# A batched graph network with an on-chip eigensolver: another order of the Householder step, and eigenvectors from the pivots that the last bisection round leaves

## The chip, the cores and the metric

One Trainium2 chip, 8 NeuronCores, float32 throughout except for a few bf16 products. Each core runs the same program on 16 of the 128 graphs; nothing is exchanged between cores, and each core computes the same eigendecomposition for itself. The metric is the device time of the slowest core in microseconds (us), lower is better. Durations below are of one profiled execution on its slowest core, core 4.

## The reference

The input is x (128 graphs, 120 nodes, 512 features) and one 120x120 adjacency matrix `adj` for all graphs.

```python
# layer 0, on h = relu(layernorm(x))
degv = A.sum(0) + A.sum(1) - diagonal(A)
Ln   = dinv[:, None] * (diag(degv) - A) * dinv[None, :]
_, U = jnp.linalg.eigh(Ln)                     # 120x120, once
agg  = einsum('vn,bvd->bnd', U, features)
out  = relu(agg @ W1 + b1) @ W2 + b2
# a non-local block on out (convolutions over the nodes, softmax over 256 positions), z = its result + out
x    = x + einsum('nv,bvd->bnd', U, z) + z
# layer 1, on h = relu(layernorm(x)): z_l = h W_lang^T, z_g = h W_grav^T, v = h W_V^T;
# K = gate * rowstochastic(relu(cosine of z_l)) + (1-gate) * rowstochastic(exp(-distance of z_g / 2 sigma^2))
x    = x + (K v) W_O^T
```

The eigenvectors U of the one 120x120 matrix have to be there before the first graph can go through layer 0, so the kernel computes them first, on chip.

## The kernel before

The program runs in four blocks, one after the other, each ending in a barrier of all engines.

1. The normalised Laplacian is built (up to about 8.8 us), and SyncE issues the loads of all inputs (the block ends at 28.6 us).
2. The Householder loop: `STEPS` = 118 steps that make the matrix tridiagonal, and that update the product of the reflections, `qt`, beside it. Partition by partition all 120 rows hold the same copy of the current row, `rowx[j % 2]`, so that every lane computes the scalars of the step for itself. In step j, with `rest` = columns j+1 to 119:
   - VectorE (DVE) takes the sum of squares of the row (L336, read out by a second instruction) and picks the lane's own entry (L338); ScalarE (ACT) takes the root (L279); DVE makes `nbeta` (L355), the reflection's column `vcols` (L360), the two pivots `ab` and `off` (L362, L364) and the reciprocals of both in one instruction (L366).
   - TensorE (PE) makes y, the matrix times the row (L252), and p, the matrix times the reflection's column (L256), each replicated over the partitions; r for `qt` (L261); then it copies the matrix into its PSUM bank by a product with the identity (L264) and adds two rank-one products of `u_row` and `vn_row` (L268, L269). ACT copies the bank back into `mat` (L293). The matrix in the bank is so made anew in every step. Between these stand products of 128x256 on an idle tile (L58) that keep PE busy.
   - DVE closes the step: the dot product `vy` of y and the row (L370, with its read-out), five small instructions (L373 to L382), of which L382 (`nh`) waits for L376, the next row (L387, which waits for ACT's scaled copy of y, L287, and for L378) and `u_row` (L390, which waits for L382).
   - GpSimd (POOL) makes `alpha`, `xcol`, v0, `vcn` and the update of `qt` (L215 to L232).
   Every engine's stream is an order written out by hand, and a wait (`wait_ge`) stands ahead of each instruction that reads what another one wrote, on the same engine too.
3. The search. After a short setting up (362.8 to 369.5 us), 3 rounds (`ROUNDS + 1`) find the eigenvalues: each computes, for 60 rows folded from both ends and for 16 or 24 shifts a lane, the pivots `table[:, i, :]` of the shifted matrix, one row after the other (L636 reciprocal, L641 product, two groups in turn). After the 59 rows DVE marks the negative pivots (L651), PE sums them over lanes (L501, L504), and DVE chooses the new intervals; it waits for PE there (L658). With the eigenvalue known (L683), DVE runs the two single pivot recurrences (top down and bottom up) over 119 rows, L719 and L722, two of each a row, then finds the position where both meet, and makes the vectors by scans (L729 to L775, `REFINE` = 2). PE transposes z, turns it back by `qt`, and a sign is chosen (L777 to L827).
   Beside DVE, PE and ACT do *side work* in this block: five weight parts (`prep.pe`, `prep.act`: 0 and 1 the products W^T W of two weights, 2 the transpose of the output weight, 3 the folded value weights, 4 small ones), and for each of the 16 graphs the layernorm, the transposes of it and its product with W1 (`front.*`). A graph needs, in order: the statistics (ACT sum, POOL, ACT square, POOL chain of four, L1035 to L1052), the relu (ACT L1057), four transposes (PE L1071), a copy (ACT L1062), the product (PE L1077), a copy (ACT L1065). `GRAPHS_OF` and `PREP_OF` deal them out to four sections: ahead of the negative pivots' sums of rounds 0, 1 and 2, and the last one beside the single pivot recurrences. PE's stream is in order, so the sums of a round stand behind the side work of its section.
4. The graphs themselves, layer 0 and layer 1 in a software pipeline (570 us to the end). The change does not touch it.

## Time and profile before

| | us |
|---|---|
| median of 2 runs (range) | 912.95 (910.94 to 914.96) |
| the profiled execution, its own time | 914.65 |
| its span, slowest core (core 4) | 912.5 |
| spans of the eight cores | 903.5 to 912.5 |
| engine busy on core 4: PE / DVE / ACT / POOL | 759.1 / 706.1 / 336.8 / 207.9 |
| Householder loop (34.3 to 360.5) | 326.2 |
| three rounds (369.5 to 492.7) | 123.2 |
| single pivots and vectors (493.5 to 561.8) | 68.3 |
| block 4 (570 to 912.5) | 342.5 |

Read it so: the span is the time from the first to the last instruction on a core, and the device time of the same execution lies 2.15 us above it. The stages follow one another, so a microsecond on the chain of one stage is a microsecond of the total. The shares of busy time are means over stages with different limits.

### The profile page before, as it was taken

How to read it: one execution, taken by the hardware profiler on the slowest of the kernel's cores; microseconds unless marked ns; L12 is line 12 of the kernel's file. 1: busy time of each engine (PE TensorE's matmuls, PEld its weight loads, DVE VectorE, ACT ScalarE, POOL GpSimd, SP SyncE). 2: the span in 40 equal slices, each digit the busy share in tenths (PEclk: the TensorE clock that was granted, in tenths of full speed). 3: DMA queues.
4: the chain of work that ended last, by engine and by line, in shares of the span. 5: the costliest groups of instructions: out<-in, count | busy, mean ns of one | idle time of the engine just before them, and what ended most of it. 6: DMA issues, size and time to landing. Idle time of an engine off the chain costs nothing. (4 is left out here: it accounts for less than half of the span.)

```text
span 912.5 us, 15842 instructions; the slowest of 8 cores (903.5 to 912.5 us)
## 1 busy us (share of the span) xinstructions
PE 759.1 (83%) x3886; PEld 531.9 (58%) x3886; DVE 706.1 (77%) x4874; ACT 336.8 (37%) x1057; POOL 207.9 (23%) x712
## 2 busy tenths in 40 slices
PE   0699999999999998547554866888999999999887
PEld 0476666667677776335342334445775777577575
DVE  1589999999999998999999998466367547636615
ACT  0244444444444444143350142235324333333331
POOL 0145555555444444111220011000000000000000
PEclk9869999999999999757555975798999999999999
DMA  8300000000000000012000000300000200200101
GB/s 166 100 2 1 2 3 1 2 2 1 2 3 1 2 2 2 3 44 93 0 1 0 1 0 1 87 1 0 1 0 1 87 1 1 86 1 1 39 5 44
DMA packets 11222, 18.08 MB, mean 20 GB/s; under 512 B 2441, under 2 KB 3075, under 8 KB 11131
## 3 DMA queue, kind: packets, MB, share of 16 engines
q1 hardware_dynamic: 11131, 17.07, 7.1%
q8 instruction: 32, 0.52, 0.3%
q14 instruction: 59, 0.48, 0.2%
HBM read 13.14 MB, written 3.93 MB: 19 GB/s over the span
## 5 line engine op out<-in xcount | busy, mean ns | idle before, releaser
L58 PE MATMUL hh_warm<-idle 128*128 128x256 bf16 x610 | 112.3, 286 | 22.0 <-DVE junk L308 22.0
L58 PEld LDWEIGHTS hh_warm<-idle 128*128 128x128 bf16 x610 | 52.3, 102 | 40.0 <-DVE junk L308 22.3
L641 DVE SCALAR_TENSOR_TENSOR pivot_table<-q_inv,fold_noff,pivot_table 120x12 f32<-120x12 f32 (+1 forms) x354 | 68.7, 236 | 0.0
L287 ACT ACTIVATE y_scaled<-hh_y,off_and_ab_inv 120x119 f32<-120x119 f32 (+58 forms) x118 | 36.8, 311 | 74.3 <-DVE junk_y L370 74.3
L268 PE MATMUL hh_matrix<-u_row,vn_row 1*120 1x120 f32 x236 | 56.6, 320 | 7.7 <-DVE u_row L390 4.9
L1379 POOL TENSOR_TENSOR rs<-ve,half_power 120x1 f32<-120x1 f32 x16 | 8.8, 548 | 227.8 <-DVE ve L1719 227.8
L636 DVE RECIPROCAL q_inv<-pivot_table 120x12 f32<-120x12 f32 (+1 forms) x354 | 59.6, 209 | 0.1
L279 ACT ACTIVATE hh_c_norm<-hh_c_s,half_power 120x1 f32<-120x1 f32 x118 | 34.8, 295 | 61.6 <-DVE junk L336 61.6
L252 PE MATMUL hh_y<-mat_a,hh_c_xcol 120*120 120x120 f32 x236 | 55.9, 320 | 1.2 <-POOL hh_c_xcol L223 1.2
L268 PEld LDWEIGHTS hh_matrix<-u_row,vn_row 1*120 1x120 f32 x236 | 34.3, 183 | 38.6 <-DVE u_row L390 38.6
L215 POOL TENSOR_TENSOR qt<-qt,q_add 120x120 f32<-120x120 f32 x118 | 52.9, 448 | 15.5 <-ACT q_add L297 9.2
L1077 PE MATMUL front_y<-w,front_ht 128*120 128x128 f32 x128 | 32.9, 439 | 18.7 <-ACT front_ht L1062 18.7
L252 PEld LDWEIGHTS hh_y<-mat_a,hh_c_xcol 120*120 120x120 f32 x236 | 34.9, 187 | 19.2 <-ACT mat_a L293 10.7
L264 PE MATMUL hh_matrix<-mat_a,ident 120*120 120x120 f32 x236 | 45.4, 275 | 0.0
L269 PE MATMUL hh_matrix<-vn_row,u_row 1*120 1x120 f32 x236 | 44.9, 270 | 0.0
L1077 PEld LDWEIGHTS front_y<-w,front_ht 128*120 128x120 f32 x128 | 28.0, 316 | 24.4 <-ACT front_ht L1062 24.4
L297 ACT ACTIVATE q_add<-hh_r,hh_c_vcn 120x120 f32<-120x120 f32 x118 | 42.0, 356 | 0.2
L293 ACT ACTIVATE mat_a<-hh_matrix 120x118 f32<-120x118 f32 (+58 forms) x118 | 26.0, 221 | 41.7 <-PE hh_matrix L269 41.7
L1583 ACT ACTIVATE prob<-bank,nmax 128x256 f32<-128x256 f32 x64 | 29.5, 473 | 27.5 <-DVE nmax L1691 27.5
L221 POOL TENSOR_TENSOR hh_c_alpha<-row_even,nudges 120x1 f32<-120x1 f32 x59 | 22.0, 372 | 64.9 <-DVE row_even L387 35.5
L1615 ACT ACTIVATE z_t<-bank 128x480 f32<-128x480 f32 x32 | 18.0, 577 | 48.7 <-PE bank L1499 24.1
L1188 PE MATMUL w_t<-wo_full_t,raw 128*128 128x512 f32 x64 | 31.6, 639 | 4.8 <-ACT wvo_hi L1212 2.8
(459 smaller groups left out, 2207.6 us busy)
## 6 DMA issues: line engine op xcount, KB each, us to landing
front_x<-in_x SPq DMA_DIRECT2D x1, 3840.0 KB, 25.1
x<-in_x SPq DMA_DIRECT2D x16, 240.0 KB, 4.6
out<-x SPq DMA_DIRECT2D x16, 240.0 KB, 2.5
raw<-in_L_gnn_W_lang SPq DMA_DIRECT2D x1, 1024.0 KB, 7.0
raw<-in_L_gnn_W_grav SPq DMA_DIRECT2D x1, 1024.0 KB, 5.4
raw<-in_L_gnn_W_O SPq DMA_DIRECT2D x1, 1024.0 KB, 5.1
raw<-in_L_gnn_W_V SPq DMA_DIRECT2D x1, 1024.0 KB, 7.5
w<-in_L_gnn_W SPq DMA_DIRECT2D x2, 256.0 KB, 25.9
```

What stands on the lines that cost most here:

```text
L58: nc.tensor.matmul(bank[:, 0:WARM_COLUMNS], idle[:, 0:P], idle[:, 0:WARM_COLUMNS], start=True, stop=True)
L215: G.tensor_tensor(qt[:, :], qt[:, :], q_add[:, :], ALU.subtract).then_inc(hh["qt"], 1)
L252: nc.tensor.matmul(ps_y[0:N, 0:N], c["xcol"][:, 0:1].to_broadcast([N, N]), mat[:, 0:N], start=True, stop=True).then_inc(hh["y"], 1)
L264: nc.tensor.matmul(ps_m[0:N, 0:N], ident[0:N, 0:N], mat[:, 0:N], start=True, stop=False)
L268: nc.tensor.matmul(ps_m[0:N, 0:N], vn_row[:, :], u_row[:, 0:N], start=False, stop=False)
L269: nc.tensor.matmul(ps_m[0:N, 0:N], u_row[:, :], vn_row[:, 0:N], start=False, stop=True).then_inc(hh["upd"], 1)
L279: A(c["norm"][:, :], c["s2"][:, :], ACT.Sqrt, bias=keep.half_power[0:N, 4:5]).then_inc(hh["norm"], 1)
L287: A(ys[:, rest], ps_y[0:N, rest], ACT.Copy, scale=pair_inv[:, 0:1]).then_inc(hh["ys"], 1)
L297: A(q_add[:, :], ps_r[0:N, 0:N], ACT.Copy, scale=c["vcn"][:, 0:1]).then_inc(hh["qm"], 1)
L636: V.reciprocal(qinv[g][:, 0:per], table[:, i - 1, part[g]]).then_inc(s_inv[g], 1)
L641: V.scalar_tensor_tensor(table[:, i, part[g]], qinv[g][:, 0:per], fold_e2[:, i - 1:i], table[:, i, part[g]], ALU.mult, ALU.add).then_inc(s ...
L1077: last = nc.tensor.matmul(front.yb[0:N, 0:HID], htf[:, c, :], w1[:, c, :], start=(c == 0), stop=(c == DC - 1))
```

## The change

Five things are changed at once.

- The Householder step. The matrix stays in its PSUM bank, with the opposite sign: one product with minus the identity ahead of the loop, and then two rank-one products a step are added to what is there; the product with the identity goes. The first of the two (`p_row` by the row) can run ahead of `u_row`; idle products stand after r (2), between the two (2) and after the second (3). PE's y is made from `xunit`, the row divided by its norm (a new POOL instruction), so DVE's next row (`nxt`) reads y straight from PSUM, without ACT's scaled copy. The tridiagonal matrix comes out scaled and is unscaled by five instructions after the loop.
- DVE's order in the step: `ab` and `off` in one instruction, then the reciprocal of `ab`, which waits for it, then `shares`, which waits for the reciprocal; after `vy` the gain, which waits for the read-out, `vyh`, which waits for the gain, the next row, `twice_k` for the first lane, and `u_row`, which waits for `twice_k`.
- The eigenvectors. The two single pivot recurrences and the choice of the meeting position go. From the table of the last round each lane picks the pivots of the shift next to its eigenvalue (a product over 60x24 elements and a reduction), four small products on PE bring both halves together, and five solves of a two-sided factorization make the vector.
- The side work goes into three sections instead of four, 6, 6 and 4 graphs, with weight parts 2, 3 and 4 all in the last.
- Within the side work, the transposes of graph g+1 are issued behind the product of g, ACT's relu of g+1 and statistics of g+2 behind the copy of g, and the folding of the value weights (part 3) subtracts from the bank that holds the product, instead of making the product twice.

The diff, cut to its core:

```diff
-GRAPHS_OF = [range(0, 3), range(3, 6), range(6, 11), range(11, B)]
-PREP_OF = [(0,), (1,), (2,), (3, 4)]
+SIDE_OF = [[("weight", 0)] + [("graph", g) for g in range(0, 6)],
+           [("weight", 1)] + [("graph", g) for g in range(6, 12)],
+           [("weight", 2), ("weight", 3), ("weight", 4)] + [("graph", g) for g in range(12, B)]]
+SCALED_BY = [7, 13, B]
+WARM_Q, WARM_EARLY, WARM_LATE = 2, 2, 3
...
+                pool.wait_ge(hh["inv"], n)
+                pool.wait_ge(hh["xcol"], n)
+                G.tensor_tensor(c["xunit"][:, :], c["xcol"][:, :], inv_row[:, j:j + 1], ALU.mult).then_inc(hh["xunit"], 1)
...
-                nc.tensor.matmul(ps_m[0:N, 0:N], ident[0:N, 0:N], mat[:, 0:N], start=True, stop=False)
-                warm(2)
+                warm(WARM_Q)
+                pe.wait_ge(hh["v0"], n)
+                pe.wait_ge(hh["p_row"], n)
+                nc.tensor.matmul(ps_m[0:N, 0:N], p_row[:, :], v_row, start=False, stop=False, skip_group_check=True)
+                warm(WARM_EARLY)
                 pe.wait_ge(hh["u"], n)
-                pe.wait_ge(hh["vn"], n)
-                nc.tensor.matmul(ps_m[0:N, 0:N], vn_row[:, :], u_row[:, 0:N], start=False, stop=False)
-                nc.tensor.matmul(ps_m[0:N, 0:N], u_row[:, :], vn_row[:, 0:N], start=False, stop=True).then_inc(hh["upd"], 1)
-                warm(3)
+                nc.tensor.matmul(ps_m[0:N, 0:N], v_row, u_row[:, :], start=False, stop=True, skip_group_check=True)\
+                    .then_inc(hh["upd"], 1)
+                warm(WARM_LATE)
...
-                act.wait_ge(hh["vy"], n)
-                A(ys[:, rest], ps_y[0:N, rest], ACT.Copy, scale=pair_inv[:, 0:1]).then_inc(hh["ys"], 1)
-                A(vn_row[:, rest], rowx[j % 2][0:1, rest], ACT.Copy, scale=pair_inv[0:1, 1:2]).then_inc(hh["vn"], 1)
+                act.wait_ge(hh["rcp"], n)
+                act.wait_ge(hh["p"], n)
+                A(p_row[:, rest], ps_p[0:1, rest], ACT.Copy, scale=c["iab"][0:1, 0:1]).then_inc(hh["p_row"], 1)
...
-                V.scalar_tensor_tensor(ab, c["alpha"][:, :], c["nbeta"][:, 0:1], c["s2m"][:, :],
-                                       ALU.mult, ALU.add)
-                V.tensor_tensor(off, c["turn"][:, :], c["nbeta"][:, :], ALU.mult).then_inc(hh["off"], 1)
-                dve.wait_ge(hh["off"], n)
-                V.reciprocal(pair_inv[:, :], pivot_pair[:, :, j]).then_inc(hh["rcp"], 1)
+                V.scalar_tensor_tensor(ab_and_off, parts[:, 0:2], nbeta, parts[:, 2:4], ALU.mult, ALU.add)\
+                    .then_inc(hh["ab"], 1)
+                dve.wait_ge(hh["ab"], n)
+                V.reciprocal(c["iab"][:, :], ab).then_inc(hh["rcp"], 1)
+                dve.wait_ge(hh["rcp"], n)
+                V.tensor_scalar(shares[:, :], facts[:, 2:4], c["iab"][:, 0:1], -1.0, ALU.mult, ALU.mult)\
+                    .then_inc(hh["shares"], 1)
...
+                V.tensor_tensor(c["gain"][:, :], c["vy"][:, :], c["iab"][:, :], ALU.mult).then_inc(hh["gain"], 1)
+                dve.wait_ge(hh["shares"], n)
+                dve.wait_ge(hh["gain"], n)
+                V.tensor_tensor(c["vyh"][:, :], c["gain"][:, :], shares[:, 0:1], ALU.mult).then_inc(hh["vyh"], 1)
+                V.scalar_tensor_tensor(nxt[:, rest], x[:, rest], c["gain"][:, 0:1], ps_y[0:N, rest],
+                                       ALU.mult, ALU.subtract).then_inc(hh["x"], 1)
                 dve.wait_ge(hh["vyh"], n)
+                dve.wait_ge(hh["p_row"], n)
+                V.scalar_tensor_tensor(c["twice_k"][0:1, :], p_row[:, j + 1:j + 2], shares[0:1, 1:2], c["vyh"][0:1, :],
+                                       ALU.mult, ALU.add).then_inc(hh["twice_k"], 1)
+                dve.wait_ge(hh["twice_k"], n)
+                V.scalar_tensor_tensor(u_row[:, rest], x[0:1, rest], c["twice_k"][0:1, 0:1], p_row[:, rest],
+                                       ALU.mult, ALU.add).then_inc(hh["u"], 1)
...
+            link(V.scalar_tensor_tensor(picked[:, :, :],
+                                        pick[:, :, :].rearrange("p a s -> p (a s)").unsqueeze(1).to_broadcast([N, HALF_N, WIDEST]),
+                                        2.0 * HUGE, table[:, :, :], ALU.mult, ALU.min))
+            V.tensor_reduce(kept[:, :, :].rearrange("p a i -> p i a"), picked[:, :, :].rearrange("p i (a s) -> p i a s", a=2),
+                            AX.X, ALU.max).then_inc(s_kept, 1)
...
-            for i in range(1, N):
...
-                    V.reciprocal(pinv[k][:, before[k]:before[k] + 1], piv[k][:, before[k]:before[k] + 1]).then_inc(s_tinv[k], 1)
...
+            for turn in range(SOLVES):
...
+                if turn:
+                    also(V.tensor_tensor_scan(inward[:, :], coef_before, outward[:, :], 0.0, ALU.mult, ALU.add))
+                dve.wait_ge(s_tv, made[0])
+                link(V.scalar_tensor_tensor(inward[:, :], inward[:, :], size if last_turn else GROWTH, pinv[:, :],
+                                            ALU.mult, ALU.mult))
+                link(V.tensor_tensor(joint[:, :], inward[:, swapped], pair_coef, ALU.mult))
+                link(V.scalar_tensor_tensor(inward[:, near], inward[:, near], grown, joint[:, :], ALU.mult, ALU.add))
+                link(V.tensor_tensor_scan(outward[:, ::-1], coef[:, ::-1], inward[:, ::-1], 0.0, ALU.mult, ALU.add))
...
+            def act_begin(act):
+                act_stats(act, 0)
+                act_relu(act, 0)
+                act_stats(act, 1)
+
+            def act_graph(act, g):
+
                 act.wait_ge(fr["t"], g + 1)
                 nc.scalar.activation(htf[:, :, :], front.tb[:, 0:DC * N].rearrange("p (c n) -> p c n", c=DC),
                                      ACT.Copy).then_inc(fr["ht"], 1)
+                if g + 1 < B:
+                    act_relu(act, g + 1)
+                if g + 2 < B:
+                    act_stats(act, g + 2)
```

## Rows read from the trace of the kernel before

**Rows 1.** Windows: loop, its slow start: length, busy of PE, PEld, DVE, ACT, POOL, clock.

```profile
34.31:360.53 326.22, 311.58 (x1998) 225.86 (x1999) 310.93 (x2951) 153.82 (x588) 163.09 (x589) 0.96 0.01 2
44.00:54.00 10.00, 10.00 (x46) 7.83 (x45) 7.94 (x68) 3.82 (x13) 3.97 (x13) 0.50 0.01 3
```

**Rows 2.** DVE timeline, mid-loop step: start us, duration us, engine, line, operation.

```profile
150.46 0.21 DVE L355 SCALAR_TENSOR_TENSOR hh_c_nbeta<-hh_c_s2sign,hh_c_inv,hh_c_nsign 120x1 f32<-120x1 f32 x1
150.70 0.24 DVE L360 SCALAR_TENSOR_TENSOR v_column_even<-ident,hh_c_nbeta,hh_c_xcol 120x1 f32<-120x1 f32 x1
150.87 0.21 DVE L362 SCALAR_TENSOR_TENSOR off_and_ab<-hh_c_alpha,hh_c_nbeta,hh_c_s2m 120x1 f32<-120x1 f32 x1
151.00 0.15 DVE L364 TENSOR_TENSOR off_and_ab<-hh_c_turn,hh_c_nbeta 120x1 f32<-120x1 f32 x1
151.18 0.17 DVE L366 RECIPROCAL off_and_ab_inv<-off_and_ab 120x2 f32<-120x2 f32 x1
151.26 0.24 DVE L370 SCALAR_TENSOR_TENSOR junk_y<-hh_y,row_even 120x81 f32<-120x81 f32 x1
151.43 0.08 DVE L370 DVE_READ_ACCUMULATOR junk_y<-hh_y,row_even 120x1 f32 x1
...
151.91 0.30 DVE L387 SCALAR_TENSOR_TENSOR row_odd<-row_even,hh_c_nt,y_scaled 120x81 f32<-120x81 f32 x1
152.13 0.28 DVE L390 SCALAR_TENSOR_TENSOR u_row<-row_even,hh_c_nh,hh_p 1x81 f32<-1x81 f32 x1
152.34 0.22 DVE L336 SCALAR_TENSOR_TENSOR junk<-row_odd 120x80 f32<-120x80 f32 x1
```

**Rows 3.** PE timeline, the same step.

```profile
150.72 0.47 PE L252 MATMUL hh_y<-mat_a,hh_c_xcol 120*120 120x120 f32 x2
```

**Rows 4.** Waits of DVE in the loop: us in total, times, longest.

```profile
DVE junk_y L370 <- PE hh_y L252: 4.9, 7, 0.8
```

**Rows 5.** DVE timeline: last choice of interval, vectors done, costs of forms used again.

```profile
406.06 2.16 DVE L665 TENSOR_TENSOR below_it<-total,col_index 120x1920 f32<-120x1920 f32 x1
489.53 0.89 DVE L614 RECIPROCAL after_zero<-after_zero 120x120 f32<-120x120 f32 x1
492.72 0.22 DVE L680 SCALAR_TENSOR_TENSOR low_edge<-ranks,widths,low_edge 120x2 f32<-120x2 f32 x1
558.97 0.41 DVE L761 TENSOR_TENSOR_SCAN fwd<-coef_top,rhs 120x120 f32<-120x120 f32 x1
561.76 0.28 DVE L777 SCALAR_TENSOR_TENSOR key<-z 120x120 f32<-120x120 f32 x1
```

**Rows 6.** PE timeline: the sums of rounds 0, 1, 2, idle before them.

```profile
403.81 1.01 PE L501 MATMUL tri_b<-negative_pivots,pair_bf 120*120 120x480 bf16 x2
449.03 1.46 PE L501 MATMUL tri_b<-negative_pivots,pair_bf 120*120 120x480 bf16 x3 [6.42 <-DVE negative_pivots L651]
489.37 1.46 PE L501 MATMUL tri_b<-negative_pivots,pair_bf 120*120 120x480 bf16 x3 [8.22 <-DVE negative_pivots L651]
```

**Rows 7.** ACT timeline: relu of graphs 0 and 1, end of graph 1's statistics.

```profile
388.28 0.81 ACT L1057 ACTIVATE front_h<-front_x,front_shift,front_rstd 120x512 f32<-120x512 f32 x1
390.63 0.19 ACT L1037 ACTIVATION_READ_ACCUMULATOR front_squares<-front_x,front_minus 120x1 f32 x1
393.60 0.80 ACT L1057 ACTIVATE front_h<-front_x,front_shift,front_rstd 120x512 f32<-120x512 f32 x1
```

**Rows 8.** POOL timeline: first and last of one graph's chain.

```profile
457.40 0.19 POOL L1046 TENSOR_TENSOR front_var<-front_square,half_power 120x1 f32<-120x1 f32 x1 [0.93 <-ACT front_squares L1037]
458.57 0.19 POOL L1052 TENSOR_TENSOR front_shift<-front_minus,front_rstd 120x1 f32<-120x1 f32 x1
```

**Rows 9.** PE timeline: one graph's transposes, its products, one value-weight product.

```profile
460.96 1.06 PE L1071 MATMUL front_t<-ident,front_h 120*128 120x120 f32 x4 [1.07 <-ACT front_h L1057]
463.14 2.06 PE L1077 MATMUL front_y<-w,front_ht 128*120 128x128 f32 x8 [1.12 <-ACT front_ht L1062]
...
500.74 3.70 PE L1188 MATMUL w_t<-wo_full_t,raw 128*128 128x512 f32 x8 [0.69 <-ACT wvo_hi L1212]
```

More of the change, by code:

```diff
@@ L32 @@
 MARGIN = 1.01
-ASIDE_FROM = 4
 SCALE = 2.0 ** 30
@@ L1236, in take_value_weights @@
             def take_value_weights(act):
-                for c in range(DC):
-                    for part in wvo:
-                        take(act, part[:, c, :], P, D)
+                for part, c in PASSES:
+                    act.wait_ge(s_wpe, taken[0] + 1)
+                    nc.scalar.activation(wvo[0 if part == "high" else 1][:, c, :], prep.bank[c % 2][:, :], ACT.Copy)\
+                        .then_inc(s_wv, 1)
+                    taken[0] += 1
             def take_small(act):
```

333 lines of the change are left out of this document (167 added, 166 removed).

## The prediction, made before the changed kernel ran

> **What bounds the kernel now.** I read the granted clock and span of every core first: nothing disturbed, the cores within 1% of each other. Then the windows, stage by stage. In the Householder loop DVE and PE are both busy nearly all the time, 311 us each of 326 [rows 1], so busy shares don't decide. The timeline of one step does: DVE's instructions stand one behind the other from L355 to the next step's L336 [rows 2], and in all 118 steps DVE waited for PE's y seven times, 4.9 us in all [rows 4]. But y is only just in time: it starts at 150.72 and takes 0.47 [rows 3], and its reader L370 starts at 151.26 [rows 2]. So DVE's queue sets the pace, with PE's chain close behind. A step takes 326.2/118 = 2.76 us. The first seven or so are slower: the window from 44 to 54 us has PE busy 10.00 of 10.00 us at a granted clock of 0.50, DVE 7.94 [rows 1]; there PE is the bound. In the rounds the question is whether the side work is done when DVE has its pivots: PE stood idle 6.42 and 8.22 us ahead of the sums of rounds 1 and 2, and not at all ahead of those of round 0 [rows 6]. The single pivots are DVE alone, a chain of two recurrences of 119 rows.
>
> **The Householder step.** Two things are to be seen in the timeline of the step [rows 2]. An instruction that waits for nothing starts 0.13 to 0.17 us after its predecessor where that has a scalar operand in memory (L360 to L362, L362 to L364), 0.07 to 0.08 where it hasn't (L366 to L370). One that waits for its predecessor starts after that one's duration and 0.03 more: L355 to L360 0.24 (duration 0.21), L364 to L366 0.18 (0.15). So an own wait behind a short instruction costs some 0.1 us. The change cuts DVE's instructions from 22 to 19, and puts more of them in such pairs.
> - From `vcols` to `vy`: before 150.70 to 151.26 = 0.56. After: 0.17 to the joint `ab` and `off`, 0.21 + 0.04 to the reciprocal, 0.16 + 0.04 to `shares`, 0.13 to `vy` = 0.75. Plus 0.19.
> - From `vy` to the next row: before 0.65. After: 0.17 to the read-out, 0.08 + 0.04 to the gain, 0.15 + 0.04 to `vyh`, 0.07 to the row = 0.55. Minus 0.10. ACT's scaled copy of y is out of this chain, but it was hardly late.
> - From the next row to the next step's L336: before 0.22 + 0.21 = 0.43. After: 0.22 to `twice_k`, 0.22 + 0.04 to `u_row`, 0.21 = 0.69. Plus 0.26.
> - The rest of the step, 0.86 us from L336 over the root to L355 and 0.24 to L360, keeps its form: `turn` and `s2m` are one instruction that takes the place of two.
>
> Sum +0.35 for a row of 81 columns. The first item is covered in part by the late y where rows are short, so I take 0.31 as the mean of the loop. In the seven slow steps PE is full before and after (one product with the identity goes, two idle ones come): nothing there. 111 x 0.31 = 34.4, rounded to **+35 us**. What PE gains is worth nothing then: y no longer waits for two products behind `u_row` but for one, so it comes about 0.3 us ahead of its reader, and nobody uses that. Bounds: if only the wait at `u_row` counts, 0.26 - 0.10 = 0.16 a step, +18; if POOL's new `xunit` or PE's idle products make y late too, 0.2 more a step, +58. The eight new instructions ahead of the loop cost about 0.8 at 0.07 to 0.16 each; those behind it, among them a reciprocal of 118 columns (0.89, [rows 5]), between nothing, if the block's last work on POOL covers them, and 1.5; I take 0.5.
>
> The Trainium skill, page "VectorE: DVE Perf Modes", section "The DRAIN you can't avoid", says that a semaphore after each Vector operation costs nothing extra, since the pipeline empties between operations anyway; its rules for authors say to lower the number of operations, not of semaphores. By that the step would get shorter by three instructions. The pairs in the timeline, 0.24 with a wait against 0.13 to 0.17 without, speak against it here [rows 2]; it is the second rival below.
>
> **The eigenvectors.** Before, from the last choice of interval (492.72) to the finished vectors (561.76) 69.0 us pass [rows 5]. After, counted from the same point: 0.8 for `chosen` and `pick`; 1440 elements in `picked` and as many in the reduction, at 2.16/1920 us each 1.6 + 1.6 [rows 5]; 0.6 for the eigenvalue: 4.6. Then PE's two products of the eigenvalue, 0.5 each by [rows 3], and four unfolding ones, 1.2, beside which DVE does its small work: 6.9. A reciprocal of 120 columns 0.93, the fix, clamp and coefficients 0.2 + 0.31 + 0.31 and eight small steps up to the first scan and the pair's factor, 1.4: 10.1. A solve is scan 0.45, product 0.31, two small ones 0.45, scan 0.45 = 1.66, by the durations 0.41 and 0.28 of [rows 5]; five without the first scan 7.85, size 0.3, two copies 0.4: 18.6. Saved: 69.0 - 18.6 = **-50.4 us** (-47 to -53: the form of the big product and the reversed reads have no row). The sign's choice behind it is untouched.
>
> **The side work.** It loses its place beside the single pivots, and has to go in front of the sums, where DVE waits. How long a graph takes: before 5.32 (393.60 - 388.28, [rows 7]). After, PE and ACT overlap neighbours, and the longest chain is that of the statistics: relu to the end of the next one's statistics 390.82 - 388.28 = 2.54 [rows 7], POOL 1.36 [rows 8] and 0.11 between the engines: 4.0. PE needs 2.06 + 1.06 [rows 9] and ACT's copy between, some 0.55, so 3.7, below that.
> - Round 0: the weights now start behind the first relu and the statistics of graph 1, 2.54 + 1.47 = 4.0 later, so ACT is free for graphs at 392.3 in place of 388.3. Six graphs, with the first transposes done: the relu of graph 6 at 392.7 + 5 x 4.0 = 412.7, its transposes done near 414.9, and the sums start then instead of at 403.81 [rows 6]: +11. DVE has nothing else to do.
> - Round 1: before, PE was done 6.42 ahead of 449.03, at 442.6 [rows 6], so three graphs at 5.2 began at 426.9, when the weights were done. That stays; six graphs end 22.7 later (as in round 0, 414.9 - 392.3 = 22.6), at 449.6: +0.6. The 6.42 of idle time is the cover, and it is used up.
> - Round 2: parts 2 to 4 and four graphs. Before, PE was done at 481.15, and five graphs at 5.3 began at 454.8, behind part 2. Folding is four products of 3.70 [rows 9] and four remainders of a quarter of that, with takes between, 20 us, plus 2 while the clock is low; the small parts 3 (an estimate); four graphs 11.7, the last two without new statistics. That ends near 491.5; the sums stood at 489.37 [rows 6]: +2.
>
> Together **+13.6**; between +7 (clock and overlap better than taken) and +22.
>
> **Sum**, against the profiled execution's 914.65 us (1.70 above the median of the two runs): 0.8 + 35 + 0.5 - 50.4 + 13.6 = -0.5, so **914 us**. Terms at their likely ends together give 896 to 934. Block 4 is untouched, and its first graphs start at a low clock before and after. About 2% is what a measurement of this kernel can tell from no change.
>
> **The rivals.**
> 1. *The graphs' chain does not overlap* (ends slower). If ACT, in order, still holds each graph to the old 5.2 us (the copy behind the statistics, the relu behind POOL), the sums come at 423.4, 458.1 and some 499.8: +19.6, +9.1, +10.4 = 39 instead of 13.6, in all 940. For it: ACT's stream is in order and each graph waits four times on others. Against: the new order has relu g+1 ahead of everything that waits. It ends over 2% slower once a graph takes over 5.15 us, (18.8/16) + 4.0. Chance 0.14.
> 2. *DVE's pace goes by the number of its instructions* (what the rule of the Trainium skill cited above amounts to). 25 records a step with the read-outs, 0.11 each; three fewer, 2.43 x 118 = 287: -39 instead of +35, in all 841. Against it stand the pairs of [rows 2]. Chance 0.10.
> 3. *Waits cost DVE only half of what the pairs show in their new places*: +17, in all 896, on the edge of faster. Chance 0.08.
> 4. *PE becomes the bound of the loop.* Seven idle products, five real ones and a wait for POOL's `xunit`; should the clock stay at its low level as in the 44 to 54 window, steps of 3.6 us run on. +60 instead of +35, in all 940 and more. Against: with DVE longer, PE has 0.3 us to spare. Chance 0.06.
> 5. That the change doesn't do what it says: the four PSUM banks and streams are plain in the diff, and I see no way.
>
> **How the numbers follow.** Forecast 0.62, rivals 0.14, 0.10, 0.08, 0.06. The forecast's own range is 896 to 934. Taking in rival 1 and most of rival 3 gives 885 to 941, which leaves out rival 2, what rival 4 has above, and the tails: 0.2. Faster by over 2%: rival 2 (0.10), most of rival 3 (0.06), the forecast's tail (0.04): 0.20. Slower: rival 1 (0.12 of 0.14), rival 4 (0.06), tail (0.02): 0.20. Within: 0.60.
>
> **What would show it.** The loop: 361 us between the first copy of the row and the last row, DVE without idle time, and y's end 0.3 us ahead of `vy`; `twice_k` to `u_row` 0.26 apart. Rival 2: pairs at the same 0.13 with and without a wait, and 2.4 us a step. The vectors: 18.6 us from the last `low_edge` to `key`. The rounds: DVE idle for PE some 13 us ahead of round 0's total, 1 to 3 ahead of the others, and relus 4.0 us apart; rival 1: 5.2 apart. I would be wrong if a wait on DVE behaves otherwise in a new place, or if the relus' distance is not set by POOL's chain.

## The result, and the profile after

The changed kernel takes 1070.64 us (median of 11 runs, 1052.9 to 1072.86) against 914.61 us for the kernel before (10 runs beside them): ratio 1.164, 95% interval 1.158 to 1.170. The forecast was 914 us, within 885 to 941; the measured time lies far outside. The profiled execution took 1066.18 us, its slowest core, core 2, 1063.0. In some executions of either kernel one to three pairs of neighbouring cores run a part of block 4 at a lower clock and end 12 us or more later, as cores 2 and 3 do here; totals are medians of all executions, ratios leave out those that were slowed most.

Where the 150.5 us between the two spans (912.5 and 1063.0) lie is read from three marks that both kernels have: the first and the last of the loop's 118 sums of x (`junk_x`) on DVE, and ACT's copy of the vectors, `z_low`. The rows of one source line give the count, the shortest, middle and longest duration in ns, and the first and last start. After:

```profile
L360 DVE SCALAR_TENSOR_TENSOR junk_x<-row_even,ident x59: 145/205/279, 33.0 to 527.5; 120x119 f32<-120x119 f32 x1, 120x117 f32<-120x117 f32 x1, 120x115 f32<-120x115 f32 x1, 120x113 f32<-120x113 f32 x1
L360 DVE SCALAR_TENSOR_TENSOR junk_x<-row_odd,ident x59: 143/204/266, 36.4 to 531.7; 120x118 f32<-120x118 f32 x1, 120x116 f32<-120x116 f32 x1, 120x114 f32<-120x114 f32 x1, 120x112 f32<-120x112 f32 x1
L489 ACT ACTIVATE z_low<-tri_c x1: 271/271/271, 700.3 to 700.3; 120x120 f32<-120x120 f32 x1
```

The same three of before:

```profile
L338 DVE SCALAR_TENSOR_TENSOR junk_x<-row_even,ident x59: 152/204/278, 34.8 to 355.5; 120x119 f32<-120x119 f32 x1, 120x117 f32<-120x117 f32 x1, 120x115 f32<-120x115 f32 x1, 120x113 f32<-120x113 f32 x1
L338 DVE SCALAR_TENSOR_TENSOR junk_x<-row_odd,ident x59: 151/203/265, 37.9 to 358.1; 120x118 f32<-120x118 f32 x1, 120x116 f32<-120x116 f32 x1, 120x114 f32<-120x114 f32 x1, 120x112 f32<-120x112 f32 x1
L452 ACT ACTIVATE z_low<-tri_c x1: 271/271/271, 562.3 to 562.3; 120x120 f32<-120x120 f32 x1
```

| stretch | before | after | difference | the prediction's terms |
|---|---|---|---|---|
| start to first step | 34.8 | 33.0 | -1.8 | +0.8 |
| loop, first to last step | 323.3 | 498.7 | **+175.4** | +35 |
| loop to `z_low` | 204.2 | 168.6 | -35.6 | +0.5 + 13.6 - 50.4 = -36.3 |
| `z_low` to the end | 350.2 | 362.7 | +12.5 | 0 |

So between the loop and `z_low` the sum is as forecast, 12.5 us came on top in the last part, and the loop missed by 140. A step takes 498.7/117 = 4.26 us, before 2.76.

The windows show why: length, busy us of PE, its weight loads, DVE, ACT and POOL with counts, and then the granted clock.

```profile
36.00:40.00 4.00, 3.63 (x19) 2.11 (x17) 3.72 (x24) 1.17 (x4) 1.46 (x7) 0.80 0.00 0
40.00:200.00 160.00, 159.98 (x636) 106.53 (x635) 118.12 (x829) 42.78 (x151) 50.63 (x225) 0.50 0.00 1
200.00:530.00 330.00, 330.00 (x1312) 220.89 (x1311) 227.09 (x1694) 80.24 (x309) 104.54 (x463) 0.50 0.00 1
700.00:1040.00 340.00, 318.12 (x1382) 220.25 (x1382) 186.35 (x507) 116.11 (x301) 13.44 (x21) 0.91 0.07 21
```

PE's clock is at full speed for the first steps, at 0.50 (1.2 GHz) from about 38 us on, and it stays there for 490 us. Before, it fell at the same place but was back at its upper level by 62 us on the profiled core, and the loop's mean was 0.96 [rows 1]. PE is busy 330.00 of 330.00 us, DVE 227.09. The step's timeline on PE, all eight groups and the first of the next step:

```profile
521.25 0.61 PE L266 MATMUL hh_y<-mat_a,hh_c_xunit 120*120 120x120 f32 x2
521.65 0.61 PE L270 MATMUL hh_p<-mat_a,v_column_even 120*120 120x120 f32 x2
522.05 0.61 PE L275 MATMUL hh_r<-qt,v_column_even 120*120 120x120 f32 x2
522.45 0.64 PE L62 MATMUL hh_warm<-idle 128*128 128x256 bf16 x2
523.01 0.75 PE L281 MATMUL hh_matrix<-row_even,p_row 1*120 1x120 f32 x2
523.70 0.61 PE L62 MATMUL hh_warm<-idle 128*128 128x256 bf16 x2
524.24 0.75 PE L284 MATMUL hh_matrix<-u_row,row_even 1*120 1x120 f32 x2
524.92 0.82 PE L62 MATMUL hh_warm<-idle 128*128 128x256 bf16 x3
525.53 0.41 PE L266 MATMUL hh_y<-mat_a,hh_c_xunit 120*120 120x120 f32 x1
```

From start to start 0.40, 0.40, 0.40, 0.56, 0.69, 0.54, 0.68, 0.61: 4.28 us without a gap. The step is what PE has to issue at 1.2 GHz, and 1.71 of it are seven idle products that compute nothing. DVE waits, where it had waited seven times in 118 steps [rows 4]; between 80 and 340 us:

```profile
DVE junk_y L395 <- PE hh_y L266: 55.2, 61, 1.0
```

0.90 us in every step. y's product stands behind all of this in PE's queue, so it is no longer just in time, as at 150.72 in [rows 3], but 0.9 us late. The 12.5 us at the end belong to the slowed pair of cores: in the last stretch above core 2 shows a granted clock of 0.91, core 0 of the same execution 0.98, and from 720 to 800 us cores 2 and 3 stand at 0.79 and 0.80, the other six at 0.98.

```profile
core 0: 1047.4 us, clock 0.704
core 2: 1063.0 us, clock 0.685
```

What brings a pair to this clock is open.

### The profile page after: what moved, and what is told of

It is laid out like the page before. It is cut to its first block and busy times, and to the rows that moved or that the text cites. A ratio compares the mean times of both kernels' runs of the same rounds, so it can differ in the third digit from the quotient of the medians.

```text
span 1063.0 us, 15226 instructions; the slowest of 8 cores (1047.4 to 1063.0 us)
## 1 busy us (share of the span) xinstructions
PE 942.0 (89%) x3864; PEld 641.8 (60%) x3864; DVE 701.3 (66%) x4055; ACT 310.5 (29%) x947; POOL 204.7 (19%) x830
## 5 line engine op out<-in xcount | busy, mean ns | idle before, releaser
L62 PE MATMUL hh_warm<-idle 128*128 128x256 bf16 x846 | 246.2, 411 | 20.8 <-DVE junk L331 20.8
L62 PEld LDWEIGHTS hh_warm<-idle 128*128 128x128 bf16 x846 | 86.1, 126 | 84.7 <-issue 49.3
L304 ACT ACTIVATE p_row<-hh_p,hh_c_iab 1x119 f32<-1x119 f32 (+58 forms) x118 | 35.7, 303 | 134.8 <-PE hh_p L270 133.8
L266 PE MATMUL hh_y<-mat_a,hh_c_xunit 120*120 120x120 f32 x236 | 71.4, 406 | 1.5 <-POOL hh_c_xunit L235 1.5
L266 PEld LDWEIGHTS hh_y<-mat_a,hh_c_xunit 120*120 120x120 f32 x236 | 62.4, 319 | 9.6 <-POOL hh_c_xunit L235 1.5
L295 ACT ACTIVATE one_s_norm_nbeta<-one_s_norm_nbeta,half_power 120x1 f32<-120x1 f32 x118 | 34.8, 295 | 99.2 <-DVE junk L358 99.2
L281 PE MATMUL hh_matrix<-row_odd,p_row 1*120 1x120 f32 x118 | 44.3, 477 | 0.0
L284 PE MATMUL hh_matrix<-u_row,row_odd 1*120 1x120 f32 x118 | 44.3, 477 | 0.0
L284 PE MATMUL hh_matrix<-u_row,row_even 1*120 1x120 f32 x118 | 44.0, 474 | 0.2 <-DVE u_row L410 0.2
L281 PE MATMUL hh_matrix<-row_even,p_row 1*120 1x120 f32 x118 | 44.0, 474 | 0.2 <-ACT p_row L304 0.2
```

The source lines that it names most:

```text
L62: nc.tensor.matmul(bank[:, 0:WARM_COLUMNS], idle[:, 0:P], idle[:, 0:WARM_COLUMNS], start=True, stop=True)
L266: nc.tensor.matmul(ps_y[0:N, 0:N], c["xunit"][:, 0:1].to_broadcast([N, N]), mat[:, 0:N], start=True, stop=True).then_inc(hh["y"], 1)
L281: nc.tensor.matmul(ps_m[0:N, 0:N], p_row[:, :], v_row, start=False, stop=False, skip_group_check=True)
L284: nc.tensor.matmul(ps_m[0:N, 0:N], v_row, u_row[:, :], start=False, stop=True, skip_group_check=True)\
L295: A(norm, s2, ACT.Sqrt, bias=keep.half_power[0:N, 4:5]).then_inc(hh["norm"], 1)
L304: A(p_row[:, rest], ps_p[0:1, rest], ACT.Copy, scale=c["iab"][0:1, 0:1]).then_inc(hh["p_row"], 1)
```

## The experiments

The ratio is against the kernel before on the same chip; the chips differ by up to 0.5% (910.5 to 914.9 us for the kernel before), so totals of two rows can differ by that alone. "Step" is from the first to the last `junk_x` of the profiled core, divided by 117, and is the better measure of the loop; "clock" is the granted clock between 80 and 340 us. "Idle products" are counted by place: in the new loop after r, between the two row products, after the second one; in the old loop ahead of the row products and after them.

| kernel | identity product | idle products | clock | step us | total us | ratio, 95% interval |
|---|---|---|---|---|---|---|
| before (old loop) | yes | 2, 3 | 1.00 | 2.76 | 914.6 | 1 |
| after (new loop) | no | 2, 2, 3 | 0.50 | 4.26 | 1070.6 | 1.164 [1.158, 1.170] |
| old loop, rest new | yes | 2, 3 | 1.00 | 2.73 | 884.8 | 0.964 [0.952, 0.976] |
| new loop, rest old | no | 2, 2, 3 | 0.50 | 4.27 | 1111.4 | 1.195 [1.193, 1.198] |
| new, 80 idle ahead | no | 2, 2, 3 | 0.50 | 4.27 | 1073.5 | 1.174 [1.172, 1.176] |
| new | yes | 2, 0, 3 | 0.85 | 3.43 | 967.9 | 1.057 [1.053, 1.061] |
| new | no | 2, 0, 3 | 0.50 | 3.47 | 958.8 | 1.053 [1.051, 1.054] |
| new | yes | 2, 2, 3 | 0.98 | 3.42 | 961.7 | 1.046 [1.043, 1.048] |
| new | yes | none | 0.50 | 3.37 | 953.7 | 1.036 [1.033, 1.039] |
| new | no | 4, 2, 3 | 0.96 | 3.45 | 956.0 | 1.046 [1.043, 1.049] |
| new, idle data not 0 | no | 2, 2, 3 | 0.50 | 4.27 | 1053.6 | 1.153 [1.150, 1.155] |
| new | no | none | 0.50 | 3.31 | 940.4 | 1.033 [1.031, 1.034] |
| old loop, rest old | yes | none | 0.50 | 3.43 | 993.4 | 1.087 [1.085, 1.089] |
| new, q behind `vcn` | yes | 2, 0, 3 | 0.88 | 3.39 | 949.7 | 1.043 [1.041, 1.044] |
| new, q behind `ab` | no | 4, 2, 3 | 1.00 | 3.29 | 946.7 | 1.032 [1.022, 1.042] |
| old loop, rest old | yes | 4, 3 | 1.00 | 2.87 | 925.5 | 1.014 [1.011, 1.016] |
| old loop, rest new | yes | 4, 3, then 2, 3 | 1.00 | 2.72 | 877.6 | 0.959 [0.955, 0.964] |

**Which half of the change.** The changed kernel with the whole loop of before put back:

> The changed kernel with the Householder loop (all engines' parts of it and its constants) of the kernel before; its one other part, five solves from the last round's pivots and the side work in three sections, stays. Theory (the whole loss lies in the new loop, whose products stay at 1.2 GHz; vectors and side work did what the terms said): 915 - 50 + 14 = about 878 us, that is 0.96 of before. Rival (the new vectors and sections lose as well, or the low clock comes with them): 915 or more. The granted clock of the loop should be back near 0.96.

884.8 us (874.8 to 908.9), a ratio of 0.964 with an interval wholly below 0.98: faster than before, with the clock at 1.00 between 80 and 340 us.

The reverse, the kernel before with the new loop only:

> The kernel before with the new Householder loop alone; the old vectors and the old four sections stay. Theory (loss is the loop's alone): clock 0.50 through the loop, 1070 + 50 - 14 = about 1105 us. Rival (the two halves of the change act on each other, say by where tiles lie or by the state in which the loop begins): well below 1070, with a clock that rises within the loop.

1111.4 us, the step 4.27. Vectors and side work are worth what was forecast in either loop (0.964 x 915 = 882 against 878 expected; 1111.4 - 1070.6 = 41 against 36), and the loss is the loop's alone. Nothing shows that the two halves act on each other.

**Is it the state in which the loop starts?**

```diff
-            warm(20)
+            warm(80)
```

> The changed kernel with 80 idle products ahead of the loop in place of 20 (some 60 x 0.11 us = 7 us more at 2.4 GHz before the first step). Theory A (the new steps cannot hold 2.4 GHz whatever the clock is at their start): as the changed kernel plus up to 7 us, the clock falls to 0.50 within some steps and stays, about 1075 us. Theory B (the fall at 38 us is an accident of the start; once up, it holds): loop of 118 steps x 3.1 to 3.3 us = 366 to 389 us in place of 503, so 930 to 960 us with a clock near 1.00.

1073.5 us, the step 4.27: the clock was at its upper level until the first steps and fell all the same. A start at full clock isn't kept by these steps.

**What PE is issued in a step.** First the old step's products in the new loop:

```diff
-WARM_Q, WARM_EARLY, WARM_LATE = 2, 2, 3
+WARM_Q, WARM_EARLY, WARM_LATE = 2, 0, 3
...
+                nc.tensor.matmul(ps_w[0:N, 0:N], ident[0:N, 0:N], mat[:, 0:N], start=True, stop=True)
                 warm(WARM_Q)
```

> The changed kernel with one identity product of 120x120 f32 per step (into the bank of the idle products) behind the product for q, and without the two idle products between the two one-row products: PE then issues in a step what it issued before the change (six f32 products, two and three idle ones), in the same order. Theory A (what PE issues in a step is what lets the clock rise): clock near 1.00 from about 60 us on, loop 118 x 3.1 to 3.3 us, 930 to 970 us. Theory B (the chain of the other engines makes the step so long, or the wait between the one-row products, that the clock stays at 1.2 GHz with any such products): clock 0.50, step 4.1 to 4.3 us, 1050 to 1075 us.

967.9 us: the clock rises, though it falls again now and then (0.85), and the kernel is 100 us faster. PE's list is no longer one than the changed kernel's, it is one f32 product more and two idle ones less. This run changed two things at once, so the next two take them apart, the first with the idle products 2, 0, 3 and no identity product, the second with the identity product and 2, 2, 3:

> The changed kernel without the two idle products between the two one-row products, and without the identity product of the run before. Theory A (the identity product is what lets the clock rise): clock 0.50 through the loop, step about 3.7 to 3.9 us (4.28 less 0.54), about 1010 to 1030 us. Theory B (the two idle products between the one-row products are what held the step long, and the clock down): clock rises as in the run with the identity product, about 960 us.

> The changed kernel with the identity product added and all idle products kept (2, 2, 3). Theory A (more work that PE does of itself in a step lifts the clock): clock above 0.8, about 960 us. Theory B (the two idle products between the one-row products lengthen the step at 1.2 GHz so that the clock never rises): clock 0.50, step 4.28 + 0.4 = 4.7 us, about 1115 us.

Without the identity product the clock stays at 0.50, but the two idle products that went are worth 0.79 us a step, not 0.54, and the total is 958.8, some 60 us below the expectation. So the 100 us of the run before came from the two idle products that went; the identity product, and with it the higher clock, is worth only 0.04 a step (3.43 against 3.47). PE's list is full here too: the two row products now follow each other 0.55 apart, and the idle ones follow after 0.54, where it was 0.69 and 0.68 with idle products between them. With everything the clock is 0.98 and the total 961.7. Theory A held for the clock in both, its price in one. Does it need this product, or would any do?

```diff
-WARM_Q, WARM_EARLY, WARM_LATE = 2, 2, 3
+WARM_Q, WARM_EARLY, WARM_LATE = 4, 2, 3
```

> The changed kernel with two more idle products a step (4, 2, 3 in place of 2, 2, 3), which take PE about as long as the identity product did (2 x 0.2 us at 1.2 GHz against 0.37 to 0.40). Theory A (it is the amount of work in a step, of any kind, that lifts the clock): clock above 0.9, step 3.4 us, 945 to 965 us. Theory B (it needs the f32 product with real data and weights, idle ones do not count as it does): clock 0.50, step 4.26 + 0.4 = 4.7 us, about 1120 us.

956.0 us. Its window on the profiled core:

```profile
80.00:340.00 260.00, 242.59 (x1409) 155.91 (x1410) 231.83 (x1631) 80.41 (x297) 98.95 (x445) 0.96 0.01 2
```

Any will do: two more products of zeros, each reading a tile that nobody needs, take 0.81 off the step, 95 us in the loop. But the length of the list doesn't put the runs in order. Where the clock of the run with the identity product and 2, 0, 3 falls to 0.50 (200 to 220 us), its step is 3.86 us (`junk_x` at 204.45, 208.31, 212.17 us), and from this shorter list the clock rises again, while from the changed kernel's 4.28 it never does. Whether the zeros matter, and the identity product alone:

> The changed kernel with 0.37 in place of 0 in the tile that the idle products read (their result is never used). Theory A (the clock follows what PE is issued, not the numbers): as the changed kernel, clock 0.50, about 1070 us. Theory B (products of zeros don't count as work for the clock): clock above 0.8, step 3.4 us, 945 to 965 us.

> The changed kernel with the identity product added and no idle products in the loop. Theory A (amount of work in a step: less here than in the run with idle products 2, 0, 3, which stayed at 0.50): clock 0.50, the step is DVE's 3.31 us or a little more, 940 to 955 us. Theory B (the identity product as such lifts the clock): clock above 0.8, y no longer late, step 3.3 us or just below, 935 to 940 us.

Neither. With 0.37 in the tile the step is 4.27 again (the lower total does not come from the loop); the identity product without idle ones leaves the clock at 0.50, and the step at 3.37.

**What the idle products cost and give.**

```diff
-WARM_Q, WARM_EARLY, WARM_LATE = 2, 2, 3
+WARM_Q, WARM_EARLY, WARM_LATE = 0, 0, 0
```

> The changed kernel without any idle product inside the loop (the 20 ahead of it stay). Theory A (at 1.2 GHz the loop is bound by what PE issues in a step, and idle products are part of it, without them lifting the clock): clock 0.50 still, step 4.28 us less some or all of the 1.7 us of idle products, down to DVE's own chain of 3.3 to 3.4 us plus its wait for y: total 960 to 1020 us. Theory B (idle products do lift the clock somewhat, or cost nothing): 1070 us or more.

940.4 us, below the range: the best of the new loop's plain variants, at 1.2 GHz throughout.

```profile
80.00:340.00 260.00, 223.35 (x781) 173.03 (x782) 235.92 (x1717) 84.35 (x312) 106.13 (x469) 0.50 0.00 1
```

PE has gaps, the profile lists one wait of DVE for y in 78 steps, and the step is nearly DVE's own, 3.31 us. 4.26 - 3.31 = 0.95 us x 117 = 111 us of the changed kernel's loss are idle products in front of real ones: 0.95 of the 1.71 that they take, as DVE is the bound before they are all gone. The old loop without them:

```diff
-                warm(2)
...
-                warm(3)
```

> The kernel before without any idle product inside its loop. In the changed kernel the idle products cost 0.95 us a step and lifted no clock; what do they do in the old loop? Theory A (there they are what lets the clock rise at 62 us): clock 0.50 through the loop, the step then set by DVE's chain and by real products at the low clock, 2.9 to 3.2 us in place of 2.76, total 925 to 965 us. Theory B (the old loop's own six products lift the clock by themselves): clock near 1.00, 2.76 us a step, 905 to 915 us.

993.4 us, 79 more than with them. The clock is 0.50, the step 3.43, beyond the 3.2 of theory A:

```profile
80.00:340.00 260.00, 232.86 (x908) 192.10 (x906) 205.36 (x1891) 100.25 (x378) 102.87 (x377) 0.50 0.00 1
```

```profile
DVE junk_y L368 <- PE hh_y L252: 48.6, 75, 0.9
```

So in the old loop the clock comes up only with the idle products (five), and this is worth 0.67 us a step; at 1.2 GHz DVE waits 0.65 us in every step, as y's product needs ACT's copy of the matrix, and this stands behind two row products that wait for `u_row`. At the low clock the new loop (3.31) beats the old one (3.43); at the high one it loses.

**Why is the new loop 3.4 us at full clock, not 3.07?** DVE's step for `ab` and `off` took 0.21 us in the changed kernel, but in the run with the identity product and 2, 2, 3 the rows of its line say

```profile
L386 DVE SCALAR_TENSOR_TENSOR ab_and_off<-alpha_turn_s2m_zero,one_s_norm_nbeta x99: 207/475/479, 61.7 to 397.2; 120x2 f32<-120x2 f32 x99
```

and the timeline has POOL's subtraction from `qt` beside it; both end at 150.84:

```profile
150.37 0.48 DVE L386 SCALAR_TENSOR_TENSOR ab_and_off<-alpha_turn_s2m_zero,one_s_norm_nbeta 120x2 f32<-120x2 f32 x1
150.39 0.44 POOL L223 TENSOR_TENSOR qt<-qt,q_add 120x120 f32<-120x120 f32 x1
```

Moving POOL's instruction behind `vcn`:

```diff
-                if j:
-                    turn_q(j - 1)
                 pool.wait_ge(hh["vcol"], n)
                 pool.wait_ge(hh["rcp"], n)
+                if j:
+                    pool.wait_ge(hh["qm"], j)
                 G.tensor_tensor(c["vcn"][:, :], vcols[j % 2][:, :], c["iab"][:, :], ALU.mult).then_inc(hh["vcn"], 1)
+                if j:
+                    turn_q(j - 1)
```

> The version with the identity product and idle products 2, 0, 3, and POOL's subtraction from qt moved behind its product for vcn, so that it no longer runs beside DVE's step for ab and off. At full clock that DVE instruction took 0.474 us there (0.209 us in the changed kernel, where POOL was idle beside it). Theory A (DVE and POOL get in each other's way): it takes 0.21 us again, the step at full clock falls from 3.33 to 3.07 us, 118 x 0.26 x the share of high clock = 25 to 31 us, about 940 us. Theory B (the 0.474 is the instruction's own, or the delay moves to another instruction beside the subtraction): about 968 us.

949.7 us (967.9 with the old order), but of these 18 us the loop has only 5, its step 3.39 in place of 3.43; from the last `junk_x` to the end the two profiled cores take 515.3 and 529.4. `ab` is back at 0.21, but the gain, now beside the subtraction, went from 0.16 to a median of 0.27, and `vyh` behind it was late by some 0.1 more: both theories hold in part, the delay goes where the subtraction goes. The last try puts it behind `ab`, in front of the instructions that read one tensor of SBUF, with idle products 4, 2, 3:

```diff
                 if j:
+                    pool.wait_ge(hh["ab"], n)
                     turn_q(j - 1)
```

> The changed kernel with idle products 4, 2, 3 (the clock was up with those, step 3.42 us), and POOL's subtraction from qt made to wait until DVE's step for ab and off is done; it then runs beside DVE's reciprocal, shares and vy. Theory A (DVE's instruction with two operands in SBUF waits for POOL's to end; nothing else separates this loop from the predicted chain): that instruction takes 0.21 us again and no other is stretched, the step is 3.42 - 0.26 = 3.16 us, the loop 31 us shorter, total 920 to 926 us. Theory B (the stretch moves to another DVE instruction, or the later qt makes PE's product for q late and with it the row products): step 3.35 to 3.5 us, 945 to 960 us.

946.7 us (936.6 to 963.3), 1.032 against 1.046 without the wait (the intervals just don't meet); the whole loop's step went from 3.45 to 3.29. The profiled core had a slow start; from 80 to 340 us it made 80 steps at a clock of 1.00, 3.25 us each. One of them:

```profile
152.17 0.22 DVE L386 SCALAR_TENSOR_TENSOR ab_and_off<-alpha_turn_s2m_zero,one_s_norm_nbeta 120x2 f32<-120x2 f32 x1
152.47 0.44 POOL L223 TENSOR_TENSOR qt<-qt,q_add 120x120 f32<-120x120 f32 x1 [0.40 <-DVE ab_and_off L386]
152.62 0.31 DVE L391 TENSOR_SCALAR shares<-one_s_norm_nbeta,hh_c_iab 120x2 f32<-120x2 f32 x1
```

`ab` takes 0.22, but `shares` 0.31 where it took 0.23; its rows over the window:

```profile
L391 DVE TENSOR_SCALAR shares<-one_s_norm_nbeta,hh_c_iab x80: 228/308/501, 81.8 to 339.4; 120x2 f32<-120x2 f32 x80
```

So 0.27 a step was taken away and some 0.1 came back in a smaller stretch. The step lies between the two theories (3.16 and 3.35), the median total at the lower end of B's. In all three orders the DVE instruction that is held ends 0.01 to 0.03 us behind POOL's subtraction, in all but a few steps (150.85 and 150.83, 152.93 and 152.91 in the rows above). Neither of the two other places tried for the subtraction is free; the rest of the step was not tried.

**Two versions of the old loop.** More idle products in every step of the kernel before, and then, in the old loop with the new vectors, in the first ten steps only:

```diff
-                warm(2)
+                warm(4)
```

> The kernel before with two more idle products a step (4 and 3 in place of 2 and 3). Theory A (they cost nothing at full clock, and end the slow start sooner): the steps between 38 and 62 us take 2.8 us in place of 3.7, the rest 2.76: 905 to 912 us, 0.3 to 0.9% below before. Theory B (PE becomes the bound, its step at full clock being longer by 0.22 us than DVE's covers): 0.1 to 0.2 us a step more, 925 to 940 us.

```diff
-                warm(2)
+                warm(4 if j < 10 else 2)
```

> The old loop with the new vectors and side work, and two more idle products in each of the first ten steps only, against the slow start. Theory A (more idle products lift the clock sooner): about 6 us below the run of the old loop with the new vectors (877 to 885), 872 to 880, ratio to before 0.955 to 0.96. Theory B (the slow start is not theirs to change): ratio 0.964 as there.

The first is 1.014: theory B, at 0.11 us a step. The second is the fastest kernel here, 877.6 us, 0.959 [0.955, 0.964]. Between 38 and 60 us its clock was at its upper level on six of eight cores (0.72 on two), against three of eight with the old counts, but the slowest core sets the time: its gain over 0.964 [0.952, 0.976] isn't shown.

## Why the prediction was wrong

**The failed step is the bound of the loop.** It said of the slow steps "PE is full before and after ...: nothing there", and against rival 4 "with DVE longer, PE has 0.3 us to spare". Both take it for granted that the clock comes back after seven steps. It did so in the old loop with that loop's list of products (without its idle ones it did not), and the change altered this list: one product with the identity less, two idle ones more, two row products apart. The 0.3 us exists at full clock only. The runs showed in its place a loop bound by PE at 1.2 GHz from 38 us to its end, 4.26 us a step; without idle products it is 3.31 at the same clock. Why this list does not bring the clock up, and shorter ones and longer ones do, stays open. Rival 4 named the mechanism, "should the clock stay at its low level ... steps of 3.6 us run on", with a chance of 0.06 and +60 us; it came with +175. Its price was wrong twice: 111 steps of 3.6 in place of 2.76 are +93, and the old loop's slow step in the window of [rows 1] is not 3.6 but 3.86:

```profile
43.40 0.60 PE L252 MATMUL hh_y<-mat_a,hh_c_xcol 120*120 120x120 f32 x2
47.26 0.60 PE L252 MATMUL hh_y<-mat_a,hh_c_xcol 120*120 120x120 f32 x2
```

The new list could have been counted from the same window: less 0.40 for the product with the identity, plus 0.56 for two idle ones, 4.02 us, which is +140 for 111 steps. The other 0.26 comes from the row products: with idle ones between them each takes 0.68 to 0.69 until the next product starts, in the old order 0.53 to 0.55.

**DVE's chain, +0.31 a step, was too small.** Without idle products the step is 3.31, +0.55; at full clock, with POOL's subtraction beside `ab`, 3.42 to 3.45. One step without idle products, at 1.2 GHz, with y's product as the last row:

```profile
150.50 0.24 DVE L395 SCALAR_TENSOR_TENSOR junk_y<-hh_y,row_odd 120x86 f32<-120x86 f32 x1
150.78 0.16 DVE L398 TENSOR_TENSOR hh_c_gain<-hh_c_vy,hh_c_iab 120x1 f32<-120x1 f32 x1
151.05 0.16 DVE L401 TENSOR_TENSOR hh_c_vyh<-hh_c_gain,shares 120x1 f32<-120x1 f32 x1
151.12 0.30 DVE L403 SCALAR_TENSOR_TENSOR row_even<-row_odd,hh_c_gain,hh_y 120x86 f32<-120x86 f32 x1
151.34 0.20 DVE L407 SCALAR_TENSOR_TENSOR hh_c_twice_k<-p_row,shares,hh_c_vyh 1x1 f32<-1x1 f32 x1
151.57 0.30 DVE L410 SCALAR_TENSOR_TENSOR u_row<-row_odd,hh_c_twice_k,p_row 1x86 f32<-1x86 f32 x1
151.80 0.23 DVE L358 SCALAR_TENSOR_TENSOR junk<-row_even 120x85 f32<-120x85 f32 x1
152.72 0.22 DVE L377 SCALAR_TENSOR_TENSOR one_s_norm_nbeta<-hh_c_s2sign,norm_inv_row,hh_c_nsign 120x1 f32<-120x1 f32 x1
152.97 0.24 DVE L382 SCALAR_TENSOR_TENSOR v_column_even<-ident,one_s_norm_nbeta,hh_c_xcol 120x1 f32<-120x1 f32 x1
153.14 0.21 DVE L385 SCALAR_TENSOR_TENSOR ab_and_off<-alpha_turn_s2m_zero,one_s_norm_nbeta 120x2 f32<-120x2 f32 x1
153.38 0.17 DVE L388 RECIPROCAL hh_c_iab<-ab_and_off 120x1 f32<-120x1 f32 x1
153.58 0.23 DVE L390 TENSOR_SCALAR shares<-one_s_norm_nbeta,hh_c_iab 120x2 f32<-120x2 f32 x1
153.80 0.25 DVE L395 SCALAR_TENSOR_TENSOR junk_y<-hh_y,row_even 120x85 f32<-120x85 f32 x1
153.01 0.75 PE L266 MATMUL hh_y<-mat_a,hh_c_xunit 120*120 120x120 f32 x2 [0.33 <-ACT mat_a L309]
```

The order of waits costs what the pairs said: `ab` to its reciprocal 0.24, that to `shares` 0.20, the row to `twice_k` 0.22, on to `u_row` 0.23. Stretch by stretch, for a row of 86 or 87 columns; the last column is the step from 150 us on of the run with the identity product and 2, 2, 3 (`vcols` 150.21, `vy` 151.22, next row 151.84, next step 152.52, `nbeta` 153.44):

| stretch | forecast | no idle products, clock 0.50 | identity product and 2, 2, 3, clock 1.00 |
|---|---|---|---|
| `vcols` to `vy` | 0.75 | 0.83 | 1.01 |
| `vy` to the next row | 0.55 | 0.62 | 0.62 |
| next row to next step | 0.69 | 0.68 | 0.68 |
| to `nbeta` | 0.86 | 0.92 | 0.92 |
| to `vcols` | 0.24 | 0.25 | 0.25 |
| sum | 3.09 | 3.30 | 3.48 |

Without idle products the first is y again: its product ends at 153.76, `vy` starts at 153.80, 0.22 behind `shares`, where it is 0.14 behind at full clock. In the second, `vyh` comes 0.27 behind the gain where 0.19 was taken (it waits for two things). The third was right. At full clock y is no longer late, but the subtraction on POOL stands beside `ab` and costs 0.27; without that the step would be 3.21. So two terms were missed: the chain itself is 0.12 longer than forecast, and the collision, which the sum did not have at all, is more than twice that. Before, `ab` ran from 150.87 to 151.08 [rows 2] and the subtraction started only at 151.00; the short instruction for `off`, which started with it, was not held (0.15):

```profile
151.00 0.45 POOL L215 TENSOR_TENSOR qt<-qt,q_add 120x120 f32<-120x120 f32 x1
```

The Trainium skill, page "SBUF — State Buffer", section "Who interferes with whom", says that a DVE instruction with two inputs in SBUF contends with a GpSimd instruction that reads SBUF, because its second input comes through an interface that the two share, and that the later one waits for the whole of the other. The trace agrees that the two contend: 0.474 in place of 0.209, and both end together. It does not bear out the order: by the rows the DVE instruction that was held started first, at 150.37 against 150.39.

**Rival 2** (DVE paced by the number of its instructions, 841 us) is refuted: with three instructions fewer DVE's own step is longer, 3.21 us even at full clock and without the collision, against 2.76, and each dependent pair kept its 0.20 to 0.27. Rival 3 (waits cost half) falls with it.

**The rounds came out as forecast.** Six graphs in the first section:

```profile
572.62 0.81 ACT L1090 ACTIVATE front_h<-front_x,front_shift,front_rstd 120x512 f32<-120x512 f32 x1 [0.90 <-POOL front_shift L1085]
576.73 0.81 ACT L1090 ACTIVATE front_h<-front_x,front_shift,front_rstd 120x512 f32<-120x512 f32 x1 [0.90 <-POOL front_shift L1085]
```

4.11 apart, the next pairs 4.01 and 4.02 (forecast 4.0; rival 1's 5.2 is out; its threshold of 5.15 should read 5.18, (18.8/16) + 4.0). The sums of the rounds:

```profile
590.63 0.95 PE L539 MATMUL tri_b<-negative_pivots,pair_bf 120*120 120x480 bf16 x2
635.72 1.46 PE L539 MATMUL tri_b<-negative_pivots,pair_bf 120*120 120x480 bf16 x3 [0.16 <-DVE negative_pivots L709]
677.44 1.41 PE L539 MATMUL tri_b<-negative_pivots,pair_bf 120*120 120x480 bf16 x3
```

From the loop's last mark to the first sums 58.9 us, before 45.7: +13.2, forecast 11 + 0.5; 2.8 of the 13.2 lie ahead of the first pivots (546.2 after, 369.8 before), among them the last step at 1.2 GHz and the unscaling. Between the sums 45.1 and 41.7, before 45.2 and 40.3 [rows 6]: -0.1 and +1.4, forecast +0.6 and +2. Together +14.5 against 14.1. DVE's waits were said to be some 13, and 1 to 3 for the others:

```profile
DVE total L716 <- PE tri_a L542: 14.4, 3, 12.2
```

**So did the vectors.** From the last choice of interval, the first row below, to `z_low` at 700.3 it is 19.5 us, before 69.6:

```profile
680.81 0.22 DVE L740 SCALAR_TENSOR_TENSOR low_edge<-ranks,widths,low_edge 120x2 f32<-120x2 f32 x1
683.16 1.66 DVE L748 TENSOR_REDUCE kept_pivots<-picked 120x120 f32<-120x1440 f32 x1
```

-50.1 against the forecast -50.4, and the big reduction takes 1.66 where 1.6 was taken. To the mark that the prediction named, `key` at 699.83, it is 19.0 against 18.6. Part of this is luck: the first scan starts 9.4 behind `low_edge` (690.16), where 10.1 was taken, and the five solves with the size take 9.3, where 8.2 was.

## What to carry to other kernels

A step whose engines are paced at full clock has a second pace, at 1.2 GHz, and a loop can be caught in it: whenever a change touches what PE is issued in a step, sum PE's list at its low-clock durations and ask whether the loop can leave that state again. Idle products are no harmless filler. They pay when they bring the clock up (79 us here, in the old loop), and cost up to their length when they don't (111 us in the new loop, 0.95 of 1.71 us a step), so their number is to be measured again after every change, zero included. And when DVE's or POOL's order changes, look at which small DVE instructions with SBUF operands come to stand beside a long one on POOL.

## What the runs showed of the hardware that I had not expected

- Time against PE's load is not monotone. For the new loop, idle products none, 2-0-3, 2-2-3, 4-2-3 give 3.31, 3.47, 4.26 and 3.45 us a step, at a clock of 0.50, 0.50, 0.50 and 0.96.
- The Trainium skill, page "TensorE: Matmul & The Clock Gate", section "Part 1: The HAM clock gate (the "warmup" mystery)", says that the slow state is the default and that activity of the engine releases it. The runs agree as far as two otherwise equal loops go: in the old one none and five idle products give 0.50 and 1.00, in the new one seven and nine give 0.50 and 0.96. But PE's busy share in the profile doesn't tell it: busy 330.00 of 330.00 us at 0.50 in the changed kernel, 242.59 of 260 at 0.96 with 4, 2, 3. Nor does the length of the list at 1.2 GHz: 3.86 us with the identity product and 2, 0, 3, from where the clock rises, 4.28 in the changed kernel, where it never does. I can't say from these runs which property of the list decides; its length, the kind of its products and their places were not varied one by one.
- DVE and POOL: an instruction on two values per lane took 0.474 us in place of 0.209 beside a 120x120 subtraction of 0.44 on POOL, and wherever the subtraction was put, the DVE instruction held by it ended with it.
- A recorded clock can be wrong, as far as pace and busy times tell. In the run with 0.37 in the tile core 1 is recorded at 1.00, with the same pace and busy times as core 4 at 0.50:

```profile
80.00:340.00 260.00, 259.98 (x1034) 173.64 (x1032) 186.58 (x1338) 66.75 (x243) 81.64 (x365) 1.00 0.00 1
```

```profile
80.00:340.00 260.00, 259.98 (x1034) 174.04 (x1034) 186.09 (x1332) 66.60 (x243) 81.55 (x365) 0.50 0.00 1
```
